# Graph attention with a mixture of experts: one transposing transfer and one exponential a tile, values split by quarters, keys projected by halves

## The chip, the cores and the metric

One core of one Trainium2 chip runs the whole program in one launch. The metric is the device time of that launch in microseconds, the lower the better.

## The reference, cut to what matters

```python
x = x + gnn(layernorm(x), adj, Wks, Wqs, Wvs, Wo)      # x is 2048 x 256
x = x + ffn(layernorm(x), ...)                          # shared and routed experts

def gnn(node_matrix, adjacency_matrix, Wks, Wqs, Wvs, Wo):
    adj = jnp.maximum(adjacency_matrix, jnp.eye(n))
    keys = jnp.einsum('nj,hjk->hnk', node_matrix, Wks)         # 8 heads of 64
    queries = jnp.einsum('nj,hjk->hnk', node_matrix, Wqs)
    values = jnp.einsum('nj,hjk->hnk', node_matrix, Wvs)
    atts = jnp.einsum('hqk,hmk->hqm', queries, keys) / key_dim ** 0.5
    atts = atts - 1e+16 * (1.0 - adj)[None, :, :]
    atts = jax.nn.softmax(atts, axis=-1)
    return jnp.einsum('hqm,hmk,hko->qo', atts, values, Wo)
```

The experts' part is the same in both kernels.

## The kernel before, in words

The attention is written out by hand for five engines that meet at semaphores. For each of 8 heads it goes through 8 **pairs** of query tiles of 128 rows, so 64 pairs. A tile's scores are 128 x 2048, made in two **halves** of 1024 keys.

The work is staged over **steps** n = 0 to 66. In step n a pair's stages are:

- **S** (TensorE, L496 and L497): the scores of pair n, four times 4 matmuls of 512 columns (tile 0 half 0, tile 0 half 1, tile 1 half 0, tile 1 half 1), each into one of three PSUM slots. VectorE takes a slot out with the mask and the running maximum (L661), and makes the bias of the exponential after a tile's second half (L666, `nbias`).
- **X** (ScalarE, L566): the exponential of a tile in place in `pr`, with the row's sum. **H** (ScalarE, L577): the f16 high part of each half into `parts`. **L** (VectorE, L673): the f16 low part of each half beside it.
- **T** (SP's queue, L292): a transposing transfer of high and low part of a half, 128 x 2048 f16, from `parts` to `turned`.
- **PV** (TensorE, L516 to L518): probabilities times values of pair n - 2, for 16 key tiles of three matmuls of 256 columns each: the first bf16 part and the second (128 weight columns) with high and with low, the third part (64 columns, and 64 of zeros) with high.
- **E** (ScalarE L581, VectorE L683) and **W** (TensorE L439 to L441, ScalarE L589, GpSimd L412): the output's high and low part, the projection of pair n - 3 by Wo, its scaling by the inverse sums (`rinv`, made by VectorE in L677 and L679, called **R** here), and the addition to `xacc`.

VectorE and ScalarE serve two tiles in a step: tile 1 of pair n - 1 in the step's first half, tile 0 of pair n in its second. So L comes as two pairs of instructions a step: low part of (n - 1, 1), then of (n, 0). The orders are the lists of `plan` (TensorE, L146), `scalar_plan` (L169) and `vector_plan` (L185), the same in every engine's loop; an engine works strictly in its own order. Of TensorE the one that matters most reads:

```python
return s[:1] + pv[:4] + s[1:2] + pv[4:8] + w + s[2:3] + pv[8:12] + s[3:] + pv[12:]
```

PV waits at key tile 0 for the first halves of both tiles of its pair to have landed in `turned`, and at key tile 8 for the second halves (L514). H of a half waits until the transfer that read the same part of `parts` one pair earlier has landed (L573). T waits for both parts and for the PV that last read its place in `turned` (L283 to L292).

At the end of a head (step with c = n % 8 = 7) queries and keys of the next head are projected (**K**, TensorE L439 to L441; ScalarE L554, L555; VectorE L644, L647), and GpSimd copies the keys' upper 64 partitions to the lower 64 by transfers (L259). S of the next head waits for all four copies (L491). The next head's values come from DRAM in two loads (L254, in steps c = 3 and c = 1) and are split into three bf16 parts by GpSimd (L351 to L364), half by half, once the PV that used the old ones is done.

Of the kernel before, what the change touches and what calls it, by code (L numbers as in the profile page):

```python
# [20 lines left out]
P = 128  # L21
# [9 lines left out]
def attention_block(nc, sem, xacc, stats, mv, ident, x, adj, Wks, Wqs, Wvs, Wo):  # L31
# [9 lines left out]
    NS = 3  # L41
# [6 lines left out]
    HK = SLOT_W // P  # L48
    WAYS = 2

    with ExitStack() as ctx:
# [12 lines left out]
        v = sb("v", [P, NT, 4 * DK], BF16)  # L64
# [9 lines left out]
        raw_v = sb("raw_v", [P, NT // 2, DK])  # L74
        rest_v = sb("rest_v", [P, NT // 2, DK])
# [9 lines left out]
        rsum = sb("rsum", [P, 2, 2, 2])  # L85
# [35 lines left out]
        s_copied = sem("s_copied")  # L121
        s_copied_first = sem("s_copied_first")
# [7 lines left out]
        s_turned = [[[sem(f"s_turned{a}{j}{half}") for half in range(2)] for j in range(2)] for a in range(2)]  # L130
# [4 lines left out]
        s_rsum = sem("s_rsum")  # L135
# [4 lines left out]
        s_zero_v = sem("s_zero_v")  # L140
# [5 lines left out]
        def plan(n):  # L146
# [65 lines left out]
        def per(d):  # L212
# [3 lines left out]
        PER = dict(copies=64, half_tile=4 * BODY, tile=2 * BODY, pair=BODY, slot=per(SLOT), buf=per(SLOT) // NS, hi=per(HI),  # L216
                   two_hi=2 * per(HI), turn=16 * BODY // 2, v=8, head=1, head2=2, wo=32)
# [44 lines left out]
        def _(sp):  # L262
# [8 lines left out]
            for a in range(2):  # L271
                sp.wait_ge(s_hi, 2 * a + 1)
                copy_k(sp, kh, a, s_copied_first)
                sp.wait_ge(s_kl, a + 1)
                copy_k(sp, kl, a, s_copied_first)
# [18 lines left out]
            def step(n, off):  # L294
                c, h = n % PAIRS, n // PAIRS
                for m, j in ((n - 1, 1), (n, 0)):
                    for half in range(2):
                        if 0 <= m < LAST:
                            turn(m, j, half, off)
# [1073 lines left out]
```

## Time and profile before

| what | value |
|---|---|
| median of 3 runs (lowest, highest) | 1231.37 us (1231.29, 1231.54) |
| the profiled execution's own time | 1231.92 us |
| its span | 1230.2 us |
| VectorE busy | 987.4 us, 80% |
| TensorE busy (matmuls) | 964.1 us, 78% |
| ScalarE busy | 748.9 us, 61% |
| GpSimd busy | 313.4 us, 25% |
| transposing transfers on SP's queue | 256, median 4.5 us from issue to landing |
| mean granted TensorE clock | 0.911 |

The span is the time from the first to the last instruction of the program on the core. A matmul's time in the profile overlaps that of the next, so the time a matmul takes from its successor is the distance of two starts. The page names a wait by its releaser: "<-DMA turned<-parts" is a wait that ended when a transfer into `turned` landed.

### The profile page before, as it was taken

How to read it: one execution, taken by the hardware profiler on the slowest of the kernel's cores; microseconds unless marked ns; L12 is line 12 of the kernel's file. 1: busy time of each engine (PE TensorE's matmuls, PEld its weight loads, DVE VectorE, ACT ScalarE, POOL GpSimd, SP SyncE). 2: the span in 40 equal slices, each digit the busy share in tenths (PEclk: the TensorE clock that was granted, in tenths of full speed). 3: DMA queues.
4: the chain of work that ended last, by engine and by line, in shares of the span. 5: the costliest groups of instructions: out<-in, count | busy, mean ns of one | idle time of the engine just before them, and what ended most of it. 6: DMA issues, size and time to landing. Idle time of an engine off the chain costs nothing. (4 is left out here: it accounts for less than half of the span.)

```text
span 1230.2 us, 19725 instructions
## 1 busy us (share of the span) xinstructions
PE 964.1 (78%) x5700; PEld 730.4 (59%) x5700; DVE 987.4 (80%) x1769; ACT 748.9 (61%) x1225; POOL 313.4 (25%) x340
## 2 busy tenths in 40 slices
PE   3767887888789877878887898778788585999990
PEld 2645665666567656656665676566566474777760
DVE  7469888898699879888986998698889548888885
ACT  1366777686678667776766787677768331444440
POOL 3120112111311321121113113211311131257761
PEclk8878998999899889989998999899899857999996
DMA  9968997798799879986987998799879599123336
GB/s 151 171 155 146 182 183 149 140 186 156 141 191 177 154 145 188 183 160 136 187 155 142 191 177 156 143 190 182 161 138 184 94 246 333 39 70 103 101 85 222
DMA packets 575787, 196.58 MB, mean 160 GB/s; under 512 B 543296, under 2 KB 566528, under 8 KB 575488
## 3 DMA queue, kind: packets, MB, share of 16 engines
q1 hardware_dynamic: 566784, 171.94, 69.6%
q0 software_dynamic: 8960, 24.13, 9.6%
q8 instruction: 19, 0.31, 0.1%
q14 instruction: 24, 0.20, 0.0%
HBM read 51.32 MB, written 14.68 MB: 54 GB/s over the span
## 5 line engine op out<-in xcount | busy, mean ns | idle before, releaser
L661 DVE CUSTOM_DVE_ANT_0 pr<-slot,mask 128x1024 f32<-128x1024 f32 x256 | 305.5, 1221 | 124.3 <-PE slot L497 100.6
L566 ACT ACTIVATE pr<-pr,nbias 128x1024 f32<-128x1024 f32 x256 | 292.1, 1142 | 131.6 <-DVE nbias L666 120.8
L516 PE MATMUL po<-turned,v 128*128 128x256 f16 x1024 | 290.8, 284 | 72.9 <-POOL v L364 36.6
L673 DVE SCALAR_TENSOR_TENSOR parts<-pr,parts 128x1024 f16<-128x1024 f32 x256 | 306.0, 1237 | 9.0 <-ACT parts L577 8.6
L517 PE MATMUL po<-turned,v 128*128 128x256 f16 x1024 | 288.3, 282 | 0.0
L518 PE MATMUL po<-turned,v 128*128 128x256 f16 x1024 | 287.7, 281 | 0.0
L577 ACT ACTIVATE parts<-pr 128x1024 f16<-128x1024 f32 x256 | 256.5, 1044 | 15.9 <-DMA turned<-parts 15.7
L496 PE MATMUL slot<-kh,q 128*128 128x512 f32 x512 | 231.9, 453 | 28.6 <-DMA kl<-kl 23.0
L497 PE MATMUL slot<-kl,q 128*128 128x512 f32 x512 | 212.0, 414 | 0.0
L516 PEld LDWEIGHTS po<-turned,v 128*128 128x128 bf16 x1024 | 102.7, 100 | 162.9 <-issue 110.2
L412 POOL TENSOR_TENSOR xacc<-xacc,y 128x512 f32<-128x512 f32 x64 | 87.0, 1359 | 420.6 <-ACT y L589 420.5
L496 PEld LDWEIGHTS slot<-kh,q 128*128 128x128 f32 x512 | 103.7, 202 | 47.8 <-issue 28.0
L589 ACT ACTIVATE y<-slot,rinv 128x256 f32<-128x256 f32 x128 | 53.6, 470 | 106.9 <-PE slot L441 106.9
L518 PEld LDWEIGHTS po<-turned,v 128*128 128x128 bf16 x1024 | 103.6, 101 | 15.0
L497 PEld LDWEIGHTS slot<-kl,q 128*128 128x128 f32 x512 | 103.6, 202 | 12.8
L517 PEld LDWEIGHTS po<-turned,v 128*128 128x128 bf16 x1024 | 103.5, 101 | 10.8
L439 PE MATMUL slot<-woh,oh 128*128 128x256 f32 x128 | 42.8, 335 | 84.8 <-DVE ol L683 83.6
L1047 PE MATMUL ps_h<-w,xT 128*128 (+1 forms) x256 | 96.2, 499 | 0.0
L439 PEld LDWEIGHTS slot<-woh,oh 128*128 128x128 f32 x128 | 24.4, 191 | 100.4 <-DVE ol L683 75.6
L1096 ACT ACTIVATE sg<-gg,acts 128x192 f32<-128x192 f32 x64 | 29.1, 455 | 84.0 <-DVE gg L1302 84.0
L1065 PE MATMUL ps_y<-w,teT 96*128 (+1 forms) x256 | 66.2, 381 | 0.0
L677 DVE TENSOR_TENSOR rinv<-rsum 128x2 f32<-128x2 f32 x64 | 59.8, 935 | 0.0
(170 smaller groups left out, 1339.9 us busy)
## 6 DMA issues: line engine op xcount, KB each, us to landing
w<-in_L_ffn_expert_w_dram SPq DMA_DIRECT2D x16, 384.0 KB, 11.0
mask<-in_adj_dram POOLq DMA_DIRECT2D x4, 1024.0 KB, 28.1
v_all<-turned SPq DMA_DIRECT2D x4, 1024.0 KB, 5.3
turned<-parts SPq DMA_TRANSPOSE x256, 4.5
raw_v<-v_all SPq DMA_DIRECT2D x14, 256.0 KB, 2.9
kh<-kh POOLq DMA_DIRECT2D x14, 256.0 KB, 4.1
kl<-kl POOLq DMA_DIRECT2D x14, 256.0 KB, 4.5
w<-in_L_ffn_expert_w_dram SPq DMA_DIRECT2D x16, 192.0 KB, 11.4
```

Of the source, the lines that this page charges most:

```text
L412: pool.tensor_tensor(xt, xt, y[:, :, :], ALU.add).then_inc(s_add, 1)
L439: pe.matmul(o, lh, rh, start=first, stop=False)
L496: pe.matmul(o[:, b * CQ:(b + 1) * CQ], qt, kh[:, cols], start=True, stop=False)
L497: last = pe.matmul(o[:, b * CQ:(b + 1) * CQ], qt, kl[:, cols], start=False, stop=True)
L516: pe.matmul(o, v[:, kt, 0:2 * DK], high, start=(kt == 0), stop=False)
L517: pe.matmul(o, v[:, kt, 0:2 * DK], low, start=False, stop=False)
L518: last = pe.matmul(o, v[:, kt, 2 * DK:4 * DK], high, start=False, stop=(kt == NT - 1))
L566: act.activation(pr[:, i, cols], pr[:, i, cols], ACT.Exp, bias=nbias[:, i:i + 1], scale=EXP_SCALE, accum_out=rsum[:, m % 2, half, j:j + 1] ...
L577: act.activation(parts[:, u % 4, 0, :], pr[:, (2 * m + j) % 4, cols], ACT.Copy, scale=LIFT).then_inc(s_high, 1)
L661: dve.tensor_tensor_reduce(pr[:, i, cols], slots[k % NS][:, :], mask[:, qt, cols], 1.0, -3.0e38, ALU.add, ALU.max, mx[:, i, half:half + 1] ...
L673: dve.scalar_tensor_tensor(parts[:, u % 4, 1, :], pr[:, (2 * m + j) % 4, cols], LIFT, parts[:, u % 4, 0, :], ALU.mult, ALU.subtract).then_ ...
L1047: last = pe.matmul(ps_h[b][:, 0:HID], xT[:, b, j, :], w1[:, e, j, :], start=(j == 0), stop=(j == J - 1))
```

## The change

- X is one instruction for a whole tile of 2048 columns; `rsum` has one sum a row, and R is the reciprocal alone, after a wait for the exponentials.
- T is one transfer for a whole tile (both halves, 128 x 4096 f16), issued after the second L; one semaphore a tile in place of one a half. PV waits for whole tiles at key tile 0; H of either half waits for the whole transfer of the pair before.
- PV: the third part has 64 weight columns and writes 64 rows; the zeros in `v` are gone. It now stands between the two others.
- The next head's values are loaded whole in step c = 3 into a `raw_v` of double size, and split in quarters of 4 key tiles, all four in step c = 1 around the addition to `xacc`.
- K's halves stand apart: TensorE puts K0 behind key tile 11 and K1 at the step's end, and S of the next head waits for the copies of its own half only. In the first step of a head S stands ahead of PV. In the last step of a head W stands where it stands in the others.
- VectorE has E between the first two S instead of behind them, and the same order in every step of the loop.

```diff
@@ plan
             if last_pair(n):
-                return s[:1] + pv[:2] + s[1:2] + pv[2:4] + s[2:3] + pv[4:6] + s[3:] + pv[6:8] + [("K", 0), ("K", 1)] + pv[8:] + w
+                return s[:1] + pv[:4] + s[1:2] + pv[4:8] + w + s[2:3] + pv[8:12] + [("K", 0)] + s[3:] + pv[12:] + [("K", 1)]
             if n % PAIRS == 0:
-                return pv[:8] + w + s[:1] + pv[8:10] + s[1:2] + pv[10:12] + s[2:3] + pv[12:14] + s[3:] + pv[14:]
+                return s[:1] + pv[:8] + w + s[1:2] + pv[8:12] + s[2:3] + pv[12:] + s[3:]
             return s[:1] + pv[:4] + s[1:2] + pv[4:8] + w + s[2:3] + pv[8:12] + s[3:] + pv[12:]
@@ scalar_plan
-            x_ = [[("X", m, j, half) for half in range(2)] if 0 <= m < LAST else [] for m, j in ((n - 1, 1), (n, 0))]
+            x_ = [[("X", m, j)] if 0 <= m < LAST else [] for m, j in ((n - 1, 1), (n, 0))]
             if last_pair(n):
-                return x_[0] + e + h_[0] + x_[1] + h_[1] + ks + w
+                return x_[0] + e + h_[0] + w + ks[:1] + x_[1] + ks[1:] + h_[1]
@@ vector_plan
-            if n % PAIRS == 0:
-                return e + low[0] + r + s + low[1]
-            return s[:2] + e + low[0] + r + s[2:] + low[1] + ks
+            return s[:1] + e + s[1:2] + low[0] + r + s[2:3] + ks[:1] + s[3:] + ks[1:] + low[1]
@@ load_v
-        def load_v(eng, h, half):
-            cols = slice(half * NT // 2 * DK, (half + 1) * NT // 2 * DK)
-            eng.dma_start(raw_v[:, :, :], v_all[bass.ds(h, 1), :, cols].rearrange("a p (t k) -> (a p) t k", k=DK)).then_inc(s_rawv, 16)
+        def load_v(eng, h):
+            eng.dma_start(raw_v[:, :, :], v_all[bass.ds(h, 1), :, :].rearrange("a p (t k) -> (a p) t k", k=DK)).then_inc(s_rawv, 16)
@@ sync
-            def turn(p, j, half, off):
-
-                u = 4 * p + 2 * j + half
-                sp.wait_ge(s_low, u + 1 + off["half_tile"])
+            def turn(p, j, off):
+
+                sp.wait_ge(s_low, 4 * p + 2 * j + 2 + off["half_tile"])
                 if p >= 2:
                     sp.sem_inc(s_sync_tick)
                     sp.wait_ge(s_pv, p - 1 + off["pair"])
                 sp.sem_inc(s_sync_tick)
-                out_ = turned[:, p % 2, half, :, :, j * P:(j + 1) * P].rearrange("p c k n -> p (c k) n")
-                sp.dma_start_transpose(out_, parts[:, u % 4, :, :].rearrange("p c n -> p (c n)")).then_inc(s_turned[p % 2][j][half], 16)
+                out_ = turned[:, p % 2, :, :, :, j * P:(j + 1) * P].rearrange("p h c k n -> p (h c k) n")
+                sp.dma_start_transpose(out_, parts[:, 2 * j:2 * j + 2, :, :].rearrange("p h c n -> p (h c n)")).then_inc(s_turned[p % 2][j], 16)
@@ gpsimd
+                def refill(parts_):
+                    if c == 1 and PAIRS <= n < LAST:
+                        for part in parts_:
+                            if part in (0, 2):
+                                pool.wait_ge(s_v_used, 2 * (h - 1) + part // 2 + 1 + off["head2"])
+                            else:
+                                pool.wait_ge((s_pv_half, s_pv)[part // 2], PAIRS * h + off["pair"])
...
+                            split_v(part, raw_v[:, part * QT:(part + 1) * QT, :], 16 * h + 4 * part + off["v"])
@@ tensor, S
-                        if jt == 0 and half == 0 and n % PAIRS == 0:
-
-                            for a in range(2):
-                                k = SLOT[max(n - 1, 0), ("K", a)]
-                                pe.wait_ge(s_free[k % NS], k // NS + 1 + off["buf"])
+                        if jt == 0 and n % PAIRS == 0:
+
+                            k = SLOT[max(n - 1, 0), ("K", half)]
+                            pe.wait_ge(s_free[k % NS], k // NS + 1 + off["buf"])
...
-                                pe.wait_ge(s_copied, 64 * (n // PAIRS) + off["copies"])
+                                pe.wait_ge(s_copied[half], 32 * (n // PAIRS) + off["copies"])
@@ tensor, PV
+                        if kt == 0:
                             for jt in range(2):
-                                pe.wait_ge(s_turned[m % 2][jt][half], 16 * (m // 2 + 1) + off["turn"])
+                                pe.wait_ge(s_turned[m % 2][jt], 16 * (m // 2 + 1) + off["turn"])
                         high, low = (turned[:, m % 2, half, c, kt % HK, :] for c in range(2))
                         pe.matmul(o, v[:, kt, 0:2 * DK], high, start=(kt == 0), stop=False)
-                        pe.matmul(o, v[:, kt, 0:2 * DK], low, start=False, stop=False)
-                        last = pe.matmul(o, v[:, kt, 2 * DK:4 * DK], high, start=False, stop=(kt == NT - 1))
+                        pe.matmul(o[0:DK, :], v[:, kt, 2 * DK:3 * DK], high, start=False, stop=False)
+                        last = pe.matmul(o, v[:, kt, 0:2 * DK], low, start=False, stop=(kt == NT - 1))
@@ scalar, X and H
-                        act.activation(pr[:, i, cols], pr[:, i, cols], ACT.Exp, bias=nbias[:, i:i + 1], scale=EXP_SCALE,
-                                       accum_out=rsum[:, m % 2, half, j:j + 1]).then_inc(s_prob, 1)
+                        act.activation(pr[:, i, :], pr[:, i, :], ACT.Exp, bias=nbias[:, i:i + 1], scale=EXP_SCALE,
+                                       accum_out=rsum[:, m % 2, j:j + 1]).then_inc(s_prob, 1)
...
-                            act.wait_ge(s_turned[(m - 1) % 2][j][half], 16 * ((m - 1) // 2 + 1) + off["turn"])
+                            act.wait_ge(s_turned[(m - 1) % 2][j], 16 * ((m - 1) // 2 + 1) + off["turn"])
@@ vector, R
-                        dve.tensor_tensor(rinv[:, m % 4, :], rsum[:, m % 2, 0, :], rsum[:, m % 2, 1, :], ALU.add).then_inc(s_rsum, 1)
-                        dve.wait_ge(s_rsum, m + 1 + off["pair"])
-                        dve.reciprocal(rinv[:, m % 4, :], rinv[:, m % 4, :]).then_inc(s_rinv, 1)
+                        dve.wait_ge(s_prob, 2 * m + 2 + off["tile"])
+                        dve.reciprocal(rinv[:, m % 4, :], rsum[:, m % 2, :]).then_inc(s_rinv, 1)
```

How the instructions stand now, first on SP's queue in the loop's first step (`parts` is the tile's high and low parts, `turned` what PV reads). Before:

```order
L289 ISA [waits s_low]
L292 DMA_TRANSPOSE turned<-parts 128x16x128 [waits s_pv]
L286 REGISTER_ALU
L292 DMA_TRANSPOSE turned<-parts 128x16x128 [waits s_low,s_pv]
L286 REGISTER_ALU
L289 REGISTER_ALU [waits s_low]
L292 DMA_TRANSPOSE turned<-parts 128x16x128 [waits s_pv]
L286 REGISTER_ALU
L292 DMA_TRANSPOSE turned<-parts 128x16x128 [waits s_low,s_pv]
```

Now:

```order
L285 ISA [waits s_low]
L288 DMA_TRANSPOSE turned<-parts 128x32x128 [waits s_pv]
L282 REGISTER_ALU
L285 REGISTER_ALU [waits s_low]
L288 DMA_TRANSPOSE turned<-parts 128x32x128 [waits s_pv]
```

Four transfers of a half became two of a whole tile, each behind the wait for both low parts.

VectorE in a plain step, from the step's first S (`pr` are the scores, `parts` the low part L, `ol` E, `rinv` R). Before:

```order
L661 ISA pr,mx<-slot,mask 128x1024
L661 ISA mx 128x1
L658 REGISTER_ALU
L661 ISA pr,mx<-slot,mask 128x1024
L661 ISA mx 128x1
L666 TENSOR_SCALAR nbias<-mx 128x1
L682 REGISTER_ALU
L683 SCALAR_TENSOR_TENSOR ol<-po,oh 128x256
L672 REGISTER_ALU
L673 SCALAR_TENSOR_TENSOR parts<-pr,parts 128x1024
L672 REGISTER_ALU
L673 SCALAR_TENSOR_TENSOR parts<-pr,parts 128x1024
```

Now:

```order
L659 ISA pr,mx<-slot,mask 128x1024
L659 ISA mx 128x1
L679 REGISTER_ALU
L680 SCALAR_TENSOR_TENSOR ol<-po,oh 128x256
L656 REGISTER_ALU
L659 ISA pr,mx<-slot,mask 128x1024
L659 ISA mx 128x1
L663 REGISTER_ALU
L664 TENSOR_SCALAR nbias<-mx 128x1
L670 REGISTER_ALU
L671 SCALAR_TENSOR_TENSOR parts<-pr,parts 128x1024
L670 REGISTER_ALU
```

E moved ahead of the second S; the second S and the low parts keep their order. TensorE's order in a plain step is unchanged: S, four key tiles of PV, S.

## Rows read from the trace of the kernel before

**Rows 1.** The page: busy us, share of the span, instructions of each engine.

```profile
PE 964.1 (78%) x5700; PEld 730.4 (59%) x5700; DVE 987.4 (80%) x1769; ACT 748.9 (61%) x1225; POOL 313.4 (25%) x340
```

**Rows 2.** The waits: who waited for whom, us in total, times, longest.

```profile
DVE pr L661 <- PE slot L497: 100.6, 50, 8.4
```

**Rows 3.** Windows: one plain step; PE, PEld, DVE, ACT, POOL busy, PEclk, DMA share, GB/s.

```profile
343.67:355.22 11.55, 10.07 (x72) 7.87 (x71) 11.28 (x18) 9.65 (x16) 1.32 (x1) 1.00 0.93 175
```

**Rows 4.** Timeline of VectorE in that step: start, us, what.

```profile
346.21 2.35 DVE L673 SCALAR_TENSOR_TENSOR parts<-pr,parts 128x1024 f16<-128x1024 f32 x2
...
351.43 2.35 DVE L673 SCALAR_TENSOR_TENSOR parts<-pr,parts 128x1024 f16<-128x1024 f32 x2
353.69 1.24 DVE L677 TENSOR_TENSOR rinv<-rsum 128x2 f32<-128x2 f32 x1
...
355.22 1.23 DVE L661 CUSTOM_DVE_ANT_0 pr<-slot,mask 128x1024 f32<-128x1024 f32 x1
```

**Rows 5.** Timeline of GpSimd and VectorE around one reciprocal.

```profile
312.44 1.28 POOL L412 TENSOR_TENSOR xacc<-xacc,y 128x512 f32<-128x512 f32 x1
312.53 0.17 DVE L679 RECIPROCAL rinv<-rinv 128x2 f32<-128x2 f32 x1
```

**Rows 6.** SP's queue, two timelines; line L292 from 340 to 376 us.

```profile
347.66 1.87 SPq L292 DMA_TRANSPOSE turned<-parts  x1
...
356.02 1.95 SPq L292 DMA_TRANSPOSE turned<-parts  x1
...
DMA to landing us min/median/max: 4.4/4.6/5.1
```

**Rows 7.** Timeline of the step after, in which the transfers came late.

```profile
360.62 0.27 PE L516 MATMUL po<-turned,v 128*128 128x256 f16 x1 [2.64 <-DMA turned<-parts]
...
361.85 0.48 PE L496 MATMUL slot<-kh,q 128*128 128x512 f32 x1
...
363.01 1.06 ACT L577 ACTIVATE parts<-pr 128x1024 f16<-128x1024 f32 x1 [1.36 <-DMA turned<-parts]
...
363.21 1.22 DVE L661 CUSTOM_DVE_ANT_0 pr<-slot,mask 128x1024 f32<-128x1024 f32 x1 [1.88 <-PE slot L497]
...
365.02 2.35 DVE L673 SCALAR_TENSOR_TENSOR parts<-pr,parts 128x1024 f16<-128x1024 f32 x2
```

**Rows 8.** Timeline of TensorE from W over S to PV.

```profile
351.56 0.39 PE L439 MATMUL slot<-woh,oh 128*128 128x256 f32 x1 [1.48 <-DVE ol L683]
...
352.38 0.40 PE L496 MATMUL slot<-kh,q 128*128 128x512 f32 x1
...
353.32 0.28 PE L516 MATMUL po<-turned,v 128*128 128x256 f16 x1
```

**Rows 9.** Timelines of one K: TensorE, ScalarE, VectorE.

```profile
392.11 0.50 PE L439 MATMUL slot<-xhT,wh 128*128 128x512 f32 x1 [0.73 <-DVE mx L661]
...
395.16 1.02 ACT L554 ACTIVATE kh<-slot 64x1024 fp32r<-64x1024 f32 x1 [0.57 <-PE slot L441]
...
398.42 1.23 DVE L644 TENSOR_TENSOR kl<-slot,kh 64x1024 fp32r<-64x1024 f32 x1
```

**Rows 10.** Line L683 (E on VectorE, one a step from step 3); that of step 63.

```profile
L683 DVE SCALAR_TENSOR_TENSOR ol<-po,oh x64: 412/415/426, 110.4 to 975.6; 128x256 fp32r<-128x256 f32 x64
...
949.01 0.41 DVE L683 SCALAR_TENSOR_TENSOR ol<-po,oh 128x256 fp32r<-128x256 f32 x1
```

**Rows 11.** Windows (us, PE busy, PEclk, DMA share, GB/s); timelines of TensorE, VectorE there.

```profile
178.90:185.70 6.80, 5.33 (x17) 0.50 1.15 203
...
438.30:445.10 6.80, 3.17 (x14) 0.50 0.61 112
...
180.37 0.77 PE L496 MATMUL slot<-kh,q 128*128 128x512 f32 x1 [2.97 <-DMA kl<-kl]
...
441.93 0.40 PE L516 MATMUL po<-turned,v 128*128 128x256 f16 x1 [5.70 <-POOL v L364]
...
446.05 1.23 DVE L661 CUSTOM_DVE_ANT_0 pr<-slot,mask 128x1024 f32<-128x1024 f32 x1 [8.39 <-PE slot L497]
```

More of the change, by code:

```diff
@@ L48, in attention_block @@
     HK = SLOT_W // P
+    QT = NT // 4
     WAYS = 2
@@ L120, in attention_block @@
         s_kl = sem("s_kl")
-        s_copied = sem("s_copied")
-        s_copied_first = sem("s_copied_first")
+        s_copied = [sem(f"s_copied{a}") for a in range(2)]
+        s_copied_first = [sem(f"s_copied_first{a}") for a in range(2)]
         s_free = [sem(f"s_free{i}") for i in range(NS)]
@@ L129, in attention_block @@
         s_low = sem("s_low")
-        s_turned = [[[sem(f"s_turned{a}{j}{half}") for half in range(2)] for j in range(2)] for a in range(2)]
+        s_turned = [[sem(f"s_turned{a}{j}") for j in range(2)] for a in range(2)]
+        s_pv_half = sem("s_pv_half")
         s_pv = sem("s_pv")
@@ L134, in attention_block @@
         s_rinv = sem("s_rinv")
-        s_rsum = sem("s_rsum")
         s_tick = sem("s_tick")
@@ L214, in per @@
             return sum(FIRST <= k[0] < FIRST + BODY for k in d)
-        PER = dict(copies=64, half_tile=4 * BODY, tile=2 * BODY, pair=BODY, slot=per(SLOT), buf=per(SLOT) // NS, hi=per(HI),
-                   two_hi=2 * per(HI), turn=16 * BODY // 2, v=8, head=1, head2=2, wo=32)
+        PER = dict(copies=32, half_tile=4 * BODY, tile=2 * BODY, pair=BODY, slot=per(SLOT), buf=per(SLOT) // NS, hi=per(HI),
+                   two_hi=2 * per(HI), turn=16 * BODY // 2, v=16, head=1, raw=16, head2=2, wo=32)
         assert PER["slot"] % NS == 0 and BODY % 4 == 0
@@ L296, in step @@
                 for m, j in ((n - 1, 1), (n, 0)):
-                    for half in range(2):
-                        if 0 <= m < LAST:
-                            turn(m, j, half, off)
+                    if 0 <= m < LAST:
+                        turn(m, j, off)
                 if 3 <= n < LAST:
@@ L349, in split_wo, with split_v @@
                 split(woh[:, :], wol[:, :], raw_o[:, :], s_rawo, (h + 1) * 32 + off["wo"], s_wo, 2 * h + off["head2"])
-            def split_v(half, raw, before):
-                ts = slice(half * (NT // 2), (half + 1) * (NT // 2))
+            def split_v(part, raw, before):
+                ts = slice(part * QT, (part + 1) * QT)
                 first, second, third = (v[:, ts, i * DK:(i + 1) * DK] for i in range(3))
@@ L377, in _ @@
             split_wo(0, zero)
-            for half in range(2):
-                ts = slice(half * (NT // 2), (half + 1) * (NT // 2))
-                pool.wait_ge(s_vcopied, (half + 1) * (NT // 2))
-                if half == 1:
-                    pool.wait_ge(s_v, 4)
-                split_v(half, v_stage[:, 0, ts, :], 4 * half)
+            for part in range(4):
+                ts = slice(part * QT, (part + 1) * QT)
+                pool.wait_ge(s_vcopied, (part + 1) * QT)
+                if part > 0:
+                    pool.wait_ge(s_v, 4 * part)
+                split_v(part, v_stage[:, 0, ts, :], 4 * part)
@@ L406, in step @@
+                refill((0, 1))
                 if n >= 3:
@@ L412, in step @@
                     pool.tensor_tensor(xt, xt, y[:, :, :], ALU.add).then_inc(s_add, 1)
+                refill((2, 3))
+                if last_pair(n):
+                    for a in range(2):
+                        k = HI[n, ("K", a)]
+                        pool.wait_ge(s_hi, 2 * k + 1 + off["two_hi"])
+                        pool.sem_inc(s_pool_tick)
+                        copy_k(pool, kh, a, s_copied[a])
+                        pool.wait_ge(s_kl, k + 1 + off["hi"])
+                        pool.sem_inc(s_pool_tick)
+                        copy_k(pool, kl, a, s_copied[a])
                 if 3 <= n < LAST:
@@ L419, in step @@
                         split_qk(h + 1, off)
-            attention(pool, step, ("tile", "pair", "v", "head", "head2", "wo", "hi", "two_hi"))
+            attention(pool, step, ("tile", "pair", "v", "head", "head2", "raw", "wo", "hi", "two_hi"))
         @block.tensor
@@ L684, in step @@
                                                  ALU.mult, ALU.subtract).then_inc(s_ol, 1)
-            attention(dve, step, ("slot", "buf", "half_tile", "pair", "hi", "two_hi"))
+            attention(dve, step, ("slot", "buf", "half_tile", "tile", "pair", "hi", "two_hi"))
             dve.wait_ge(s_add, LAST - 2)
```

70 lines of the change are left out of this document (26 added, 44 removed).

## The prediction

> **What bounds the kernel now.** The page first: no engine is busy all the time; VectorE leads with 80%, TensorE has 78% [rows 1]. The waits show that the two take turns: VectorE waits 100.6 us in all for scores [rows 2]. So I read single steps. A plain step takes 11.55 us, and VectorE is busy for 11.28 of it, TensorE for 10.07, the DMA engines for 93% [rows 3]: there VectorE sets the pace. E comes once a step; from step 3 at 110.4 to step 63 at 949.01 lie 838.6 us for 60 steps [rows 10], mean 13.98. The 2.4 us over a plain step are stalls at the head's ends (values not yet split, keys not yet copied) and one step a head of 13.6 us, which shows best what this change touches. In it the transfers were issued at 356.02 instead of right behind the low part, because SP's queue was busy with loads [rows 6]. PV began when the first half had landed (360.62), S behind its four key tiles at 361.85, VectorE got the scores at 363.21 after 1.88 us idle, and ended the pair of low parts at 365.02 + 2.35 = 367.37 [rows 7]. That is a ring: low parts of (n - 1, 1), transfer, four key tiles of PV, second S, low parts of (n, 1). In plain steps of before it has slack: 0.23 from the first low part's end (346.21 + 1.22) to the issue at 347.66, 4.5 to land, 0.1, 2.6 to VectorE, 1.8 over maximum, bias and E, 1.2 for the next first low part, 10.4 against 11.55.
>
> **The change, part by part.**
>
> *One transfer a tile.* It waits for the second low part too (1.1 us later), and moves twice the bytes before PV may start. No row has such a transfer. From below: it lands as soon as a half does, 4.6 us [rows 6]. From above: as the two halves do one behind the other, from the issue of the first at 356.02 to 363.01, where ScalarE's wait for the second ends, 7.0 less 0.1 of semaphore [rows 6, 7]. Halves that follow each other land about 2.3 us apart, so a half is some 2.3 us of fixed time and 2.3 of streaming, and the whole some 6.8; I take 6.8, since the DMA engines are 93% busy in the plain step [rows 3] and nothing in the rows says that they stream faster. The ring is then: 0.25 to the issue, 6.8, and from landing to the end of the second low part 6.55 (367.37 less 360.49, which is 6.88, less 0.33 for E, which now stands ahead of the second S): **13.6 us a step**, above the 11.55 of now and above all the engines' work.
>
> The Trainium skill (DMA: Bandwidth & Descriptors, Latency and other measured facts) speaks for a better figure: 261 GB/s for a transposing transfer with a gap in its middle dimension, 350 to 400 where it is contiguous. The rows' half streams 512 KB in 2.3 us, some 230 GB/s; by the page's higher figure a whole tile would stream in about 2.6 to 3.0 us. That is the rival below; its price there comes from rows.
>
> *Clock.* In a step of 13.6 us TensorE does 9.85 us of work in one run, by distances of starts: 4 x 1.23 for PV [rows 7], 0.82 for W and 4 x 0.94 to 1.02 for S [rows 7, 8]. Then it waits 3.7 us for the landing. Each of the ten pauses of 2.97 us or more up to 560 us has a stretch at half clock (1.2 GHz) beside it, of 3.4 us or longer; two are in [rows 11]. From the start of PV to VectorE's S it took 441.93 to 446.05, 4.12 us, after such a pause, and 360.62 to 363.21, 2.59, at 2.4 GHz [rows 7, 11]: 1.5 us more. The bounds are 0 and 1.5 a step; I take 0.9, as the slow stretch does not always lie on the restart. Step: **14.5 us**.
>
> *R without the addition.* The addition's two inputs are in SBUF and it waits out GpSimd's; it takes 1.24 us in a plain step [rows 4]. The reciprocal has one input and took 0.17 while GpSimd's addition ran [rows 5]. So VectorE's work falls by 1.27 to 10.3 us a step. Alone that would be worth up to 1.27 a plain step; here it is hidden, since VectorE waits for the ring. So is the shorter exponential on ScalarE (9.65 us of 11.55 busy [rows 3]).
>
> *64 weight columns in the third part.* W's matmuls, with f32 weights, stream 256 columns as PV's do: 0.82 us for six is 0.137 with the handover, against 0.103 a matmul of PV [rows 7, 8]. So 16 third parts cost 0 to 0.5 us a step; I take 0, as most of the 0.137 is the handover. The Trainium skill (TensorE: Matmul & The Clock Gate, Weight-path perf modes) speaks against the edit: fast weight load needs 128 weight columns and no FP32, so the third part loses it. By W, which by that rule never has it, the loss is those 0.5 us at most.
>
> *K.* From landing b in the last step of a head, all by distances of starts: PV 1.23, S 1.0, PV 1.23, W 0.8, S 1.05, PV 1.23, so K0 starts at b + 6.6; 3.0 for K0 [rows 9], copy 1.05, VectorE's two 2.5: 13.2; S there 1.3: 14.5. TensorE goes on with S, PV and K1 to b + 14.8; copy, VectorE's two: 18.4; low parts 2.3: 20.75. Then the next head's first S 1.15 and E 0.4: 22.3. Its W stands ahead of the second S and waits for this E: 0.85; second S to VectorE 1.35: 24.5; bias and low parts 3.8: 28.4. The ring's mark in this step is b + 6.55, so this step takes 21.85, **8.3 over the others**. The copies of half 0 land before b + 18, where TensorE needs them no earlier; PV of that step needs a transfer from b + 13.6. What hides them is VectorE, busy up to b + 20.75.
>
> *Values.* Loaded whole in c = 3, used in c = 1: no wait. GpSimd follows PV in c = 1 with quarters and ends some 13 us behind b; the next PV starts at b + 13.6 or later and needs quarter by quarter. So the stall of before (5.70 us once a head [rows 11]) goes. GpSimd's reads against VectorE's low parts delay the latter as now. If quarters come late by a few us, it is up to 2 us a head; I take 0. SP's queue: five loads stand behind the second transfer of c = 3, in a time in which the ring waits, so the 13.6 us step has no successor.
>
> *Ends.* Steps 1 and 2 have the ring too, and 16 small instructions in place of 8 stand ahead of the first transfer: +4; after step 63, one longer landing: +2. Bounds 0 and 10.
>
> **The sum.** 60 x 14.5 + 7 x 8.3 = 928 against 838.6: +89.5; with the ends +95.5. On the profiled execution's own time, 1231.92 (its median over the runs is 1231.37, 0.5 lower), that is 1327; I say **1325 us**.
>
> **The rivals.**
>
> 1. *The clock holds.* TensorE's pause of 3.7 us costs nothing on the ring: 60 x 13.6 + 58 = 874, +35.5 and 6: **1273**. Against it: all ten pauses of that size. For it: of those of 2.3 to 2.9 us some cost nothing.
> 2. *The clock falls every time,* with the full 1.5, and slow matmuls at the head's ends too (1.5 x 7 more): 60 x 15.1 + 58 + 10 = 974: +136 and 6: **1373**.
> 3. *The other side: the whole transfer streams faster than two halves.* The ring closes at 13.6 only with 6.8 us to land. Break-even is where 60 steps and 7 x 8.3 give 838.6, a step of 13.0 with the clock's charge in it; without such a charge that is a landing of 6.2, and with 0.9 of 5.3. Half way between the bounds, 5.6 to 5.7, the step is 12.4 and the pause 2.6; I charge 0.3: 60 x 12.7 + 58 = 820, -18.5 and +6: **1219**. At the lower bound, 4.6, the step is 11.4 and the time 1141. For it: the source's run in a partition doubles to 8 KB, one issue in place of two. Against it: 93% busy DMA engines, and landings 2.3 us apart while both halves queue. By the Trainium skill's figure above the landing would be near 5.1, so this rival's side.
> 4. *No change within 0.2%:* a landing just at the break-even.
>
> That the change does not do what it says is excluded by the orders shown: each transfer waits for both low parts, PV for both tiles.
>
> **How the numbers follow.** Forecast 0.50, rival 1 0.22, rival 2 0.10, rival 3 0.13, rival 4 0.05. A measurement of this kernel tells 0.2%, some 2.5 us, from no change. Slower: 0.82; same 0.05; faster 0.13. The range goes from 1240 to 1373: it holds the forecast, the first rival and rival 2 up to its sum, and leaves out rival 3 and a little above.
>
> **What would show it.** In the changed profile: L288 (the transfer) with some 6.8 us to landing; E to E 14 to 15 us in plain steps, more even than now; in each, TensorE idle before PV, ended by "DMA turned<-parts", 3 us or more, and VectorE idle ahead of its second S, ended by TensorE; PEclk under the 0.911 of now; no wait for `v` and none for the copies; the reciprocal at 0.17 us. If the landing is under 6 us, or the E distances are under 13 us, the ring is not what bounds, and the prediction is wrong.

## The result, and the profile after

| | before | after |
|---|---|---|
| median of 4 runs (lowest, highest) | 1231.33 us (1229.28, 1231.54) | 1371.63 us (1369.25, 1378.69) |
| the profiled execution's own time, its span | 1231.92, 1230.2 | 1369.41, 1367.7 |
| mean granted TensorE clock | 0.911 | 0.926 |

The ratio is 1.1153, with a 95% interval of 1.1107 to 1.1199: some 140 us slower, where 94 were forecast.

First the page of the changed kernel: the busy line, the three lines of PV (512 and 514 with 128 weight columns, 513 with 64), and the scores on VectorE.

```profile
PE 1182.8 (86%) x5700; PEld 667.5 (49%) x5700; DVE 931.2 (68%) x1705; ACT 718.8 (53%) x969; POOL 330.6 (24%) x403
...
L513 PE MATMUL po<-turned,v 128*64 128x256 f16 x1024 | 313.4, 306 | 0.0
L659 DVE CUSTOM_DVE_ANT_0 pr<-slot,mask 128x1024 f32<-128x1024 f32 x256 | 312.4, 1222 | 283.8 <-PE slot L494 264.2
...
L514 PE MATMUL po<-turned,v 128*128 128x256 f16 x1024 | 297.3, 290 | 0.0
L512 PE MATMUL po<-turned,v 128*128 128x256 f16 x1024 | 292.1, 285 | 90.8 <-DMA turned<-parts 90.8
```

VectorE now waits 264.2 us for scores, against 100.6 [rows 2], as the ring says. But TensorE is busy for 219 us more with the same 5700 matmuls [rows 1]; no term of the prediction has that. The line of the transfer (duration on SP's queue, then issue to landing):

```profile
L288 SPq DMA_TRANSPOSE turned<-parts x128: 4699/4812/5832, 76.5 to 1097.5; - x128
...
DMA to landing us min/median/max: 6.6/6.7/8.5
```

The landing is as forecast. The queue itself is held for 4.8 us by each, though. One step at full clock, from PV to PV (PE, PEld, DVE, ACT, POOL busy, PEclk, DMA share, GB/s):

```profile
413.68:427.86 14.18, 13.44 (x71) 6.93 (x71) 10.19 (x18) 9.17 (x12) 1.28 (x1) 1.00 0.79 148
```

Compared with [rows 3], VectorE's work fell from 11.28 to 10.19 us and TensorE's rose from 10.07 to 13.44 of 14.18. Its pause is 0.74 us and not 3.7. TensorE's timeline at the start of the next step (start, length, what, idle before) shows why:

```profile
427.86 0.27 PE L512 MATMUL po<-turned,v 128*128 128x256 f16 x1 [0.74 <-DMA turned<-parts]
428.06 0.30 PE L513 MATMUL po<-turned,v 128*64 128x256 f16 x1
428.29 0.28 PE L514 MATMUL po<-turned,v 128*128 128x256 f16 x1
428.41 0.27 PE L512 MATMUL po<-turned,v 128*128 128x256 f16 x1
...
429.98 0.47 PE L493 MATMUL slot<-kh,q 128*128 128x512 f32 x1
```

The starts lie 0.20, 0.23 and 0.12 us apart: 0.55 for a key tile, where [rows 7] have (361.85 - 360.62) / 4 = 0.31. Four key tiles take 2.12 us and not 1.23. TensorE's weight loads have rows of their own (PEld), and those of the same stretch show where the time goes:

```profile
428.06 0.11 PEld L513 LDWEIGHTS po<-turned,v 128*64 128x64 bf16 x1
428.28 0.10 PEld L514 LDWEIGHTS po<-turned,v 128*128 128x128 bf16 x1
428.30 0.10 PEld L512 LDWEIGHTS po<-turned,v 128*128 128x128 bf16 x1
```

The loads of L513 and L514, each of another width than the load before, start only with their own matmuls (428.06 and 428.29). The load of L512, as wide as the one before it, starts 0.11 us ahead of its matmul (428.41), while the matmul before still runs. So it is all through this run: in the stretches at full clock the median lead is 2 to 4 ns over the 1901 matmuls of PV with a change of width, and 109 ns without one.

The rest of the ring, on VectorE and SP's queue:

```profile
431.33 1.23 DVE L659 CUSTOM_DVE_ANT_0 pr<-slot,mask 128x1024 f32<-128x1024 f32 x1 [1.94 <-PE slot L494]
...
432.81 2.35 DVE L671 SCALAR_TENSOR_TENSOR parts<-pr,parts 128x1024 f16<-128x1024 f32 x2
435.08 0.16 DVE L676 RECIPROCAL rinv<-rsum 128x2 f32<-128x2 f32 x1
```

```profile
435.33 4.92 SPq L288 DMA_TRANSPOSE turned<-parts  x1
```

From one landing to the next, 427.72 to 441.98, it is 14.26 us: PV waits 0.14, four key tiles 2.12, S up to VectorE 1.35, S and bias and low parts 3.83, issue 0.17, landing 6.65. The low parts' end (435.16) and the transfer meet: the ring is closed, and TensorE runs beside it.

The starts of E (tile `ol`, VectorE) give the steps' lengths. Three of one head and the first of the next:

```profile
396.83 0.42 DVE L680 SCALAR_TENSOR_TENSOR ol<-po,oh 128x256 fp32r<-128x256 f32 x1
414.76 0.42 DVE L680 SCALAR_TENSOR_TENSOR ol<-po,oh 128x256 fp32r<-128x256 f32 x1
428.97 0.42 DVE L680 SCALAR_TENSOR_TENSOR ol<-po,oh 128x256 fp32r<-128x256 f32 x1
452.94 0.42 DVE L680 SCALAR_TENSOR_TENSOR ol<-po,oh 128x256 fp32r<-128x256 f32 x1
```

Two steps stand out: 396.83 to 414.76, 17.93 us (c = 5), and 428.97 to 452.94, 23.97 (the last of the head). Means over all heads, from the same rows of each kernel (c is the step in the head; the last column sums a head):

| E to E, us | c=0 | 1 | 2 | 3 | 4 | 5 | 6 | 7 | head |
|---|---|---|---|---|---|---|---|---|---|
| before | 18.2 | 12.1 | 19.2 | 11.7 | 13.6 | 11.6 | 11.5 | 14.9 | 112.9 |
| after | 14.9 | 16.8 | 14.4 | 13.3 | 15.0 | 17.2 | 14.2 | 24.0 | 129.8 |
| e1_wide | 13.5 | 15.9 | 15.2 | 12.9 | 15.7 | 14.7 | 15.6 | 23.5 | 127.0 |
| e3_halves | 14.5 | 12.1 | 13.3 | 13.1 | 13.4 | 13.5 | 13.2 | 23.1 | 116.1 |
| e4_wide_halves | 13.4 | 11.3 | 10.8 | 11.3 | 11.2 | 14.3 | 11.0 | 18.8 | 102.0 |
| e11_pool_loads | 13.6 | 11.3 | 10.8 | 11.3 | 12.2 | 11.5 | 10.8 | 19.0 | 100.5 |

In step 5 of after the transfer came late, behind a held queue. SP in the steps before (start, length on the queue):

```profile
386.78 0.39 SPq L243 DMA_DIRECT2D raw_qk<-in_L_gnn_Wqs_dram  x1
387.27 0.42 SPq L243 DMA_DIRECT2D raw_qk<-in_L_gnn_Wks_dram  x1
388.03 0.34 SPq L251 DMA_DIRECT2D raw_v<-v_all  x1
388.56 1.17 SPq L247 DMA_DIRECT2D raw_o<-in_L_gnn_Wo_dram  x2
389.98 10.86 SPq L288 DMA_TRANSPOSE turned<-parts  x2
```

The transfer ahead of them, issued at 381.59, holds the queue until 386.38, and the five loads start only then, at 386.78. By distances of starts they hold it for 389.98 - 386.78 = 3.2 us. The next transfer, whose low parts had ended at 388.76, follows at 389.98 and lands at 397.84, 7.86 us later. PV waits 3.08 us for it, and the clock is at half for 3.4 us of that step. What of the step's 17.9 us belongs to the queue and what to the clock is not separated: e1 below has the same loads on the same queue, and its step 5 takes 14.7 us, no more than its other steps.

### The profile page after: what moved, and what is told of

The parts are those of the page before. It is cut to its first block and busy times, and to the rows that moved or that the text cites. A ratio compares the mean times of both kernels' runs of the same rounds, so it can differ in the third digit from the quotient of the medians.

```text
span 1367.7 us, 19080 instructions
## 1 busy us (share of the span) xinstructions
PE 1182.8 (86%) x5700; PEld 667.5 (49%) x5700; DVE 931.2 (68%) x1705; ACT 718.8 (53%) x969; POOL 330.6 (24%) x403
## 5 line engine op out<-in xcount | busy, mean ns | idle before, releaser
L659 DVE CUSTOM_DVE_ANT_0 pr<-slot,mask 128x1024 f32<-128x1024 f32 x256 | 312.4, 1222 | 283.8 <-PE slot L494 264.2
L512 PE MATMUL po<-turned,v 128*128 128x256 f16 x1024 | 292.1, 285 | 90.8 <-DMA turned<-parts 90.8
L513 PE MATMUL po<-turned,v 128*64 128x256 f16 x1024 | 313.4, 306 | 0.0
L564 ACT ACTIVATE pr<-pr,nbias 128x2048 f32<-128x2048 f32 x128 | 256.4, 2003 | 83.4 <-DVE nbias L664 74.9
L514 PE MATMUL po<-turned,v 128*128 128x256 f16 x1024 | 297.3, 290 | 0.0
L400 POOL TENSOR_TENSOR xacc<-xacc,y 128x512 f32<-128x512 f32 x64 | 82.3, 1286 | 656.4 <-ACT y L587 656.4
L493 PE MATMUL slot<-kh,q 128*128 128x512 f32 x512 | 227.7, 445 | 9.4 <-PE slot L439 4.8
L513 PEld LDWEIGHTS po<-turned,v 128*64 128x64 bf16 x1024 | 110.2, 108 | 207.6 <-issue 180.7
L512 PEld LDWEIGHTS po<-turned,v 128*128 128x128 bf16 x1024 | 102.0, 100 | 168.6 <-issue 148.0
L514 PEld LDWEIGHTS po<-turned,v 128*128 128x128 bf16 x1024 | 98.3, 96 | 131.2 <-issue 16.7
L494 PEld LDWEIGHTS slot<-kl,q 128*128 128x128 f32 x512 | 103.1, 201 | 13.1
L971 POOL DMA_INDIRECT expert_results<-yo,give x48 | 48.0, 1001 | 43.6 <-DVE yo L1311 33.2
L960 POOL DMA_INDIRECT xn<-expert_rows,take x48 | 48.0, 1000 | 32.3 <-issue 22.5
```

Source lines behind the costliest of these rows:

```text
L400: pool.tensor_tensor(xt, xt, y[:, :, :], ALU.add).then_inc(s_add, 1)
L493: pe.matmul(o[:, b * CQ:(b + 1) * CQ], qt, kh[:, cols], start=True, stop=False)
L494: last = pe.matmul(o[:, b * CQ:(b + 1) * CQ], qt, kl[:, cols], start=False, stop=True)
L512: pe.matmul(o, v[:, kt, 0:2 * DK], high, start=(kt == 0), stop=False)
L513: pe.matmul(o[0:DK, :], v[:, kt, 2 * DK:3 * DK], high, start=False, stop=False)
L514: last = pe.matmul(o, v[:, kt, 0:2 * DK], low, start=False, stop=(kt == NT - 1))
```

## The experiments

Twelve kernels ran, in three groups of four (e1 to e4, e5 to e8, e9 to e12), each group beside the kernel before on the same chip; its medians there were 1231.95, 1232.37 and 1235.17 us. Ratios are to the kernel before, and across groups they compare better than medians.

### Two parts of the change, undone one by one and together

`e1_wide` gives the third part its 128 weight columns back (64 of values, 64 of zeros) and leaves the rest of the change. The rest of the values' split is made in place, which makes room for the zeros.

```diff
-        v = sb("v", [P, NT, 3 * DK], BF16)
+        v = sb("v", [P, NT, 4 * DK], BF16)
...
-                        pe.matmul(o[0:DK, :], v[:, kt, 2 * DK:3 * DK], high, start=False, stop=False)
+                        pe.matmul(o, v[:, kt, 2 * DK:4 * DK], high, start=False, stop=False)
```

> The changed kernel with the third part of PV back at 128 weight columns (64 of them zeros); the quarter's rest is made in place in raw_v to find the room. Theory 'narrow' (each change between 128 and 64 weight columns lays a weight load bare, 0.22 us a key tile, 0.9 us for the four key tiles in the ring and 3.5 us of TensorE's work a step): four key tiles of PV take 1.23 us again instead of 2.12, TensorE's work falls from 13.4 to 9.9 us a step. Theory 'ring' as I predicted it: landings of one transfer are then 13.3 to 13.6 us apart in plain steps, plus 0 to 1.5 us where TensorE's clock falls in the pause; 1258 to 1327 us in all. Rival 'transfer is free': the whole-tile transfer costs nothing and the narrow third part is the whole loss; then this is 1232 us or less.

`e2_before_narrow` is the kernel before with the 64 columns alone, in the middle as in the change.

```diff
-                        pe.matmul(o, v[:, kt, 0:2 * DK], low, start=False, stop=False)
-                        last = pe.matmul(o, v[:, kt, 2 * DK:4 * DK], high, start=False, stop=(kt == NT - 1))
+                        pe.matmul(o[0:DK, :], v[:, kt, 2 * DK:3 * DK], high, start=False, stop=False)
+                        last = pe.matmul(o, v[:, kt, 0:2 * DK], low, start=False, stop=(kt == NT - 1))
```

> The kernel before with nothing changed but the third part of PV: 64 weight columns, and between the two others. Narrow: the four key tiles take 2.12 us, TensorE's work in a plain step goes from 9.9 to 13.4 us, over VectorE's 11.55, so plain steps take 13.4 to 13.8 and the time is 1290 to 1340 us. If the narrow matmul only costs something together with the whole-tile transfer, it stays within 1225 to 1245.

`e3_halves` is the change with a transfer and a semaphore a half again; `e4_wide_halves` has both edits undone.

```diff
-                sp.wait_ge(s_low, 4 * p + 2 * j + 2 + off["half_tile"])
+                u = 4 * p + 2 * j + half
+                sp.wait_ge(s_low, u + 1 + off["half_tile"])
...
-                        if kt == 0:
+                        if kt % HK == 0:
```

> The changed kernel with the transposing transfers back at half a tile (two a tile, a semaphore each, PV and H waiting for halves), the third part still narrow. TensorE's work of 13.4 us a step bounds plain steps; the ring is 11 us and slack. 1255 to 1300 us. If the ring alone made the loss, it would be under 1230.

> Both undone together: the changed kernel with half-tile transfers and the 128-column third part. What is left of the change: one exponential a tile, R without the addition, E earlier, values by quarters, keys by halves. If narrow and ring are the only losses, VectorE bounds the plain step at 10.3 to 10.7 us and the head's end loses less than before: 1090 to 1160 us. If another part of the change loses too, it stays over 1200.

| | 64 columns | 128 columns |
|---|---|---|
| one transfer a tile | 1371.63 (after), 1.1153 | 1350.79 (e1), 1.0979 [1.0959, 1.0999] |
| a transfer a half | 1266.34 (e3), 1.0277 [1.0257, 1.0297] | 1154.55 (e4), 0.9381 [0.9366, 0.9397] |

And e2: 1303.69 us, 1.0594 [1.0576, 1.0612]. e2, e3 and e4 lie in the ranges expected of them; e1 lies 24 us above its own, which ended at 1327. So the narrow part costs 72 us on the kernel before, 112 with halves (1266.34 - 1154.55), and 21 on top of the whole-tile transfer. The whole-tile transfer costs 196 with wide weights and 105 with narrow ones. The two overlap: each fills part of the time that the other leaves idle. All the rest of the change is worth 77 us to the good (before to e4). With the narrow part in both it is worth 37 of them (e2 to e3), so the narrow part alone hides half.

Why only 21 on top of the whole-tile transfer? TensorE of e1 shows what the wide part gives up. Two groups of four key tiles of the same PV, its first behind the pause and a later one, each with the S behind it:

```profile
404.30 0.37 PE L515 MATMUL po<-turned,v 128*128 128x256 f16 x1 [3.63 <-DMA turned<-parts]
...
406.67 0.77 PE L495 MATMUL slot<-kh,q 128*128 128x512 f32 x1
...
412.19 0.28 PE L515 MATMUL po<-turned,v 128*128 128x256 f16 x1
...
413.43 0.48 PE L495 MATMUL slot<-kh,q 128*128 128x512 f32 x1
```

Around a pause of 3.63 us the granted clock is half (1.2 GHz): four key tiles take 2.37 us, and 1.24 later, at 2.4 GHz. In the stretch around it PEclk is 0.50 (columns as in the window above, then the waits for transfers):

```profile
403.12:409.94 6.82, 5.64 (x23) 3.85 (x24) 1.81 (x4) 2.00 (x2) 0.00 (x0) 0.50 0.88 168
```

```profile
PE po L515 <- DMA turned<-parts: 203.7, 55, 17.8
```

Over the 60 steps from step 3 to step 63, stretches at half clock sum to 256 us in e1 (mean clock 0.861) and to 88.7 in after (0.926). Of the 51 steps of e1 from step 5 on that are not a head's last, 6 have under 1 us at half clock and take 12.8 to 13.5 us, a little under the forecast ring of 13.6. 19 have over 5.5 us at half clock, and they take 15.8 to 16.3. Such steps are 2.5 to 3 us longer, where the forecast's bound for the clock was 1.5; the average of 14.8 is 1.2 over the ring, where 0.9 was charged. In after the narrow matmuls fill most of the pause: 30 of the same 51 steps have no half clock, and take 14.2 us on average.

### What in the narrow part costs

`e5_grouped` takes four key tiles at a time and orders their twelve matmuls as 1 wide, 4 narrow, 7 wide: two changes of width instead of eight, the same matmuls.

```diff
-                        pe.matmul(o, v[:, kt, 0:2 * DK], high, start=(kt == 0), stop=False)
-                        pe.matmul(o[0:DK, :], v[:, kt, 2 * DK:3 * DK], high, start=False, stop=False)
-                        last = pe.matmul(o, v[:, kt, 0:2 * DK], low, start=False, stop=(kt == NT - 1))
+                            pe.matmul(o, v[:, ks_[0], 0:2 * DK], hi_[0], start=(ks_[0] == 0), stop=False)
+                            for k_, hi_k in zip(ks_, hi_):
+                                pe.matmul(o[0:DK, :], v[:, k_, 2 * DK:3 * DK], hi_k, start=False, stop=False)
...
```

> The changed kernel with the 12 matmuls of four key tiles in another order: one wide, the four narrow (64 weight columns), the other seven wide, so two changes of width in place of eight. The reading is the time from the first matmul of PV to the S behind it. Theory 'change of width' (a load is laid bare only where the width changes, some 0.1 us each): 1.4 to 1.5 us instead of 2.12. Theory 'every narrow load' (each narrow load is laid bare, whatever stands before): 1.7 to 1.8. If order does not matter: 2.12. In time little comes back, since the whole-tile transfer then bounds with the clock falling, as in the run with the wide third part: 1345 to 1365 us.

Measured 1347.86 us, 1.0921 [1.0881, 1.0961], the time of e1. TensorE's timeline from PV to S:

```profile
419.76 0.28 PE L515 MATMUL po<-turned,v 128*128 128x256 f16 x1
419.97 0.62 PE L517 MATMUL po<-turned,v 128*64 128x256 f16 x4
420.53 0.50 PE L519 MATMUL po<-turned,v 128*128 128x256 f16 x3
420.87 0.60 PE L521 MATMUL po<-turned,v 128*128 128x256 f16 x4
421.22 0.47 PE L493 MATMUL slot<-kh,q 128*128 128x512 f32 x1
```

1.46 us, against 2.12 with eight changes and 1.23 with none: 0.09 to 0.12 us a change of width. Narrow behind narrow runs at the pace of the wide ones: in this run their starts lie 0.109 us apart and their loads start 0.107 ahead (medians at full clock).

`e6_96` is e4 with 96 weight columns in the third part (64 of values, 32 of zeros).

```diff
-                        pe.matmul(o, v[:, kt, 2 * DK:4 * DK], high, start=False, stop=False)
+                        pe.matmul(o[0:96, :], v[:, kt, 2 * DK:2 * DK + 96], high, start=False, stop=False)
```

> The kernel with half transfers and wide third part (1154.6 us), with 96 weight columns in the third part, 64 of values and 32 of zeros. Theory 'fewer than 128': any count under 128 loses the hidden load: four key tiles take about 2.1 us, 1260 to 1275 us as with 64. Theory 'half of the array': only 64 columns or fewer change something (the array is split otherwise): 1.23 us and 1150 to 1160 us.

Measured 1154.29 us, 0.9367 [0.9337, 0.9396], the same as e4. TensorE's starts:

```profile
426.77 0.28 PE L517 MATMUL po<-turned,v 128*128 128x256 f16 x1
426.89 0.27 PE L518 MATMUL po<-turned,v 128*96 128x256 f16 x1
427.00 0.27 PE L519 MATMUL po<-turned,v 128*128 128x256 f16 x1
427.10 0.27 PE L517 MATMUL po<-turned,v 128*128 128x256 f16 x1
```

They lie 0.10 to 0.12 us apart. The weight load of the second:

```profile
426.77 0.13 PEld L518 LDWEIGHTS po<-turned,v 128*96 128x96 bf16 x1
```

It starts 0.12 us ahead of its matmul, as between equal widths. So a width under 128 costs nothing by itself, and neither does a change of width by itself; it is the change between 128 and 64, where the load starts only with its own matmul. Why TensorE doesn't start it sooner there, no row tells. Widths between 64 and 96, or under 64, were not tried.

### Parts that looked like gains

`e7_add` puts an addition with two inputs in SBUF (the sums and zeros) back ahead of e4's reciprocal; `e10_exp_halves` takes e4's exponential in halves again, which needs that addition.

```diff
-                        dve.reciprocal(rinv[:, m % 4, :], rsum[:, m % 2, :]).then_inc(s_rinv, 1)
+                        dve.tensor_tensor(rinv[:, m % 4, :], rsum[:, m % 2, :], none[:, :], ALU.add).then_inc(s_rsum, 1)
+                        dve.wait_ge(s_rsum, m + 2 + off["pair"])
+                        dve.reciprocal(rinv[:, m % 4, :], rinv[:, m % 4, :]).then_inc(s_rinv, 1)
```

```diff
-                        act.activation(pr[:, i, :], pr[:, i, :], ACT.Exp, bias=nbias[:, i:i + 1], scale=EXP_SCALE,
-                                       accum_out=rsum[:, m % 2, j:j + 1]).then_inc(s_prob, 1)
+                        act.activation(pr[:, i, cols], pr[:, i, cols], ACT.Exp, bias=nbias[:, i:i + 1], scale=EXP_SCALE,
+                                       accum_out=rsum[:, m % 2, half, j:j + 1]).then_inc(s_prob, 1)
```

> The kernel with half transfers and wide third part, with an addition of two SBUF operands (the sums and zeros, 128 x 2) again ahead of the reciprocal, as before the change. If it waits out GpSimd's addition as before, it takes 1.1 to 1.24 us in most steps and VectorE, which has little slack in this kernel (its plain steps are 10.8 to 11.3 us against 10.3 of work), passes most of it on: 1175 to 1215 us. If TensorE's or the transfers' side bounds, it is hidden: 1150 to 1160.

> The kernel with half transfers and wide third part, with the exponential again in halves and so the addition again in R. The run with the addition alone took 1181.9 us. ScalarE's work rises by 0.3 us a tile (2 x 1.33 against 2.00 and 0.19 for the sum's reading), 0.6 a step, to about 10.2 us: if it hides behind VectorE, 1180 to 1190 us; if ScalarE bounds with it, 1195 to 1220.

Measured 1181.88 us, 0.9596 [0.9563, 0.9629], and 1182.21 us, 0.9587 [0.956, 0.9614]. The addition costs 27 us; the single exponential by itself is worth nothing that can be measured (ScalarE's busy time rises from 719.5 to 748.5 us from e7 to e10, and hides). The addition's line in e7 (ns, minimum, median, maximum):

```profile
L686 DVE TENSOR_TENSOR rinv<-rsum,none x64: 145/150/1259, 72.6 to 909.5; 128x2 f32<-128x2 f32 x64
```

Most take 0.15 us, some 1.26, which is the length of GpSimd's addition [rows 5]; the mean is 410 ns, so 26 us over 64, about the 27 measured.

### The ring opened by order

`e8_s_first` is e1 with both scores of tile 0 ahead of PV, so the second S no longer waits for the landing; the last step of a head has the same edit. `e9_s_first_halves` is the control, the same order on e4.

```diff
-            return s[:1] + pv[:4] + s[1:2] + pv[4:8] + w + s[2:3] + pv[8:12] + s[3:] + pv[12:]
+            return s[:2] + pv[:8] + w + s[2:3] + pv[8:12] + s[3:] + pv[12:]
```

> The kernel with the wide third part and whole-tile transfers (1350.8 us), with one thing moved: TensorE makes both scores of tile 0 ahead of PV's first eight key tiles, not one of them behind four. Ring theory: the second S no longer waits for the landing, so the ring of 13.5 us is open, and what is left of the transfer's time goes through ScalarE's high part (0.2 + 6.7 + 1.1 + 2.4 = 10.4 us): plain steps of 10.4 to 11.5 us, 1150 to 1200 us, with the same transfers. If the whole-tile transfers cost through something else (the DMA engines, SP's queue), it stays over 1300.

> Control for the moved S: the same order (both scores of tile 0 ahead of PV) on the kernel with half transfers and wide third part (1154.6 us). The ring of that kernel is about 10.2 us through the first half, near VectorE's 10.3, so if the 90 us that the order gave with whole-tile transfers came from the ring, it gives little here: 1140 to 1160 us. If the order is better for another reason (slots, W's place), it gives tens of us here too: under 1130.

Measured 1260.46 us, 1.022 [1.0187, 1.0252], and 1138.27 us, 0.9221 [0.9197, 0.9245]. e8 is thus 60 us above its expected 1200, and e9 just under its 1140. By medians the order gives 16 us with half transfers (e4 to e9) and 90 with whole ones (e1 to e8), by ratios 20 and 94. So some 74 us of the 196 that the whole-tile transfer costs can be put down to the ring's second S, but 122 us stay between e8 and e9, the same two kernels but for the size of the transfer. The waits of e8:

```profile
PE po L515 <- DMA turned<-parts: 159.5, 35, 9.7
...
ACT parts L578 <- DMA turned<-parts: 116.8, 56, 11.8
```

PV and the high parts still wait for whole landings, and 158 us of the 60 steps lie at half clock, against 51 in e9. Of the same 51 steps as above, the 22 without half clock take 10.6 to 12.4 us, and the 10 with over 5.5 us of it 15.5 to 18.8. A head's last step takes 23.9 us for 18.6 in e9, 37 us in seven heads. Whether the pauses, the clock that falls around them or the wait of the high parts leads was not settled.

### The loads on SP's queue

`e11_pool_loads` is e4 with the next head's five loads issued from GpSimd's queue in the same step; `e12_s_first_pool_loads` has the order of e9 too.

```diff
+                    if c == 3 and h < H - 1:
+                        pool.wait_ge(s_wqk, 2 * (h + 1) + off["head2"])
+                        pool.sem_inc(s_pool_tick)
+                        load_qk(pool, h + 1 + off["head"], s_nextqk)
...
```

> The kernel with half transfers and wide third part, with the next head's five loads of step c = 3 issued from GpSimd's queue, with semaphores of their own, and not from SP's, where they hold up the transposing transfers. The step of 14.3 us (E to E from c = 5) goes to 11 to 12: 3 x 8 us less, 1125 to 1140 us. If that step is long for another reason (DMA engines shared with the loads, the split of queries and keys on GpSimd), it stays 1150 to 1160.

> Both together: both scores of tile 0 ahead of PV, and the loads from GpSimd's queue, with half transfers and the wide third part. If neither hinders the other, it is the faster of the two or a little under it: 1115 to 1140 us.

Measured 1143.07 us, 0.9259 [0.9222, 0.9296], by medians 11.5 us less than e4, by ratios 0.0122 or 15 us, and just over the expected 1140. Step 5 falls from 14.3 to 11.5 us as expected, but step 4 rises from 11.2 to 12.2, so a head gains 1.5 us (102.0 to 100.5) and not 2.8. e12: 1130.03 us, 0.9170 [0.9125, 0.9215], the fastest version, 8.3% below the kernel before.

## Why the prediction was right in sign and too small in size

**What bounds, and the ring: right, but not the whole cost of the transfer.** The landing came at 6.6 to 6.7 us (6.8 taken), the issue 0.17 behind the low part (0.25), and the rest as worked out; the steps of e1 with under 1 us at half clock took 12.8 to 13.5 us for 13.6. The undone transfer (e3, e4) shows that the whole-tile transfer costs 105 to 196 us. The opened ring (e8) gave back some 74 of the 196; what carries the other 122 stays open. Rival 3, the transfer that streams faster, is refuted by the line of L288. Between half a tile (4.5 us) and a whole one (6.7) lie 2.2 us for 512 KB, some 240 GB/s as an estimate. The Trainium skill (DMA: Bandwidth & Descriptors, Latency and other measured facts) has 350 to 400 GB/s for a contiguous transposing transfer and 261 for one with a gap in its middle dimension. Here it is near the lower one; the rival took the higher, and the measurement decides.

**64 weight columns: the step that failed.** "I take 0", with a bound of 0.5 us a step, was worked out from W's matmuls. The trace shows 2.12 - 1.23 = 0.89 us for four key tiles, so 3.6 us a step; TensorE's busy time rose by 3.4 in the windows. W was the wrong neighbour: its six matmuls all have 128 weight columns, so no row of it has a change of width, and even the upper bound came from there. It should have said that no row of before has 64 weight columns, and widened the bound. In time the step is worth 21 us where the whole-tile transfer leaves pauses (e1 to after), 72 on the kernel before and 112 with halves. The Trainium skill (TensorE: Matmul & The Clock Gate, Weight-path perf modes) spoke against the edit. It was right in direction, and the rows of the loads agree with its rule: 64 columns load in 0.106 to 0.110 us and 96 in 0.123, against 0.098 for all 128 (medians at full clock). But the slower load is not what cost the time. In e6 it stays hidden and costs nothing, and so it does in e5, where narrow ones in a row keep the pace. The time is lost where the width changes between 128 and 64, and there the rows show the load starting only with its matmul.

**Clock: right mechanism, charged too low, and for a case that after is not.** It was worked out for a pause of 3.7 us. Such pauses exist in e1, where the mean of c = 0 to 6 is 14.8 us for 14.5 and steps with long half-clock stretches are 2.5 to 3 us longer than those without, where the bound was 1.5. In after the pause is 0.74 us in the step shown, and 90.8 us in all. So both signs, a PEclk under 0.911 and 3 us or more idle before each PV, did not come. The time lies on rival 2's 1373, but not by its mechanism: the clock didn't fall every time, and the narrow part, which no rival had, made up the difference. That the two agree is luck.

**The sum.** The 60 steps took 968.6 us (E at 110.60 and 1079.16), 928 forecast, so 40.6 us are missing here, of 42.4 against the profiled execution's own time (1327 forecast, 1369.41 measured): 60 times 0.6 (mean of c = 0 to 6 was 15.1 for 14.5) and 7 times 0.6 (the head's last step 8.9 over the others for 8.3). Of the 42, 19 are missing without the narrow part too: e1's profiled execution took 1345.85 us where the same sum says 1327, and its steps 14.8 for 14.5 and 23.5 for 22.8. The narrow part adds the other 23.6. At full clock it puts 0.89 on the ring. What else makes up the 15.1 are half-clock stretches (88.7 us in all), step 5, and step 1 with 16.8, which was not followed up.

**Ends.** Start +0.2 for +4, behind step 63 +7.3 for +2. Together 7.5 for 6, which is luck: neither was right.

**K: right.** 24.0 us with the narrow part and 23.5 with the wide one, 22.8 forecast with the clock's charge.

**Values and R: right, and hidden.** The wait for `v` [rows 11] is gone, and c = 2 fell from 19.2 to 14.4, in e4 to 10.8. R is worth 27 us once nothing hides it (e7). A cover that was forecast ("VectorE waits for the ring") is shown by the 77 us that e4 gains. VectorE's work was worked out as 10.3 us a step; 11.28 less 1.27 is 10.0, and the window shows 10.19. The sum does not use it.

**"So the 13.6 us step has no successor": wrong.** The transfer's hold on the queue, 4.8 us, wasn't counted, nor what is queued behind it. It kept the loads back to 386.78, and the next transfer behind them. With halves e11 shows what such a hold is worth, 2.8 us in step 5 and 1.5 a head; with whole tiles no run takes the loads off the queue.

## What to carry to other kernels

A merged transfer saves an issue and gives back the overlap: before joining two halves, follow the ring from producer over landing to the next producer and add the whole landing. An operation of a shape that the trace lacks has no near neighbour in rows with the same width all through; keep its upper bound wide, since it repeats 1024 times. And two losses that share idle time don't add: undo both together as well as each alone, or part of the gains beneath stays unseen (here 77 us, of which e2 against e3 shows 37).

## What was not expected of the hardware

- A matmul with 64 weight columns between ones with 128 adds 0.22 us at 256 moving columns (0.89 for the four of two changes each), 0.09 to 0.12 us a change of width. With 96 columns, or with narrow ones in a row, it costs nothing. The rows of the weight loads show it: the load starts 2 to 4 ns ahead of its matmul at such a change, and some 0.11 us ahead elsewhere.
- A transposing transfer of a megabyte holds its queue for 4.7 to 5.8 us of the 6.7 that it takes to land; small loads behind it wait that long.
- TensorE's idle time fell (its pauses over 0.7 us in the 60 steps sum to 160 us before and 80 after) and the mean clock rose from 0.911 to 0.926, while the kernel became 11% slower. The mean clock is no measure of a kernel.
